# Selective-scan stage with units of two states over a whole 512-step chunk, and two reordered loops behind it

### Which function is being tuned?

```python
dt = softplus(dt_r @ dt_proj_w.T + dt_proj_b)
dA = jnp.exp(dt[..., None] * A)                       # [t, d, n]
dBx = dt[..., None] * Bv[:, :, None, :] * xc[..., None]
def step(h, inps):
    dA_t, dBx_t, C_t = inps
    h = dA_t * h + dBx_t
    y = jnp.einsum('bdn,bn->bd', h, C_t)
    return (h, y)
y = scan(step) + xc * D
return y * silu(z) @ out_proj_w.T
...
v = jnp.einsum('bsd,bhse,hedp->bhsp', x, gv, Wv)      # 16 heads, 8 experts
att = softmax(q @ k.T / 8)
o = att @ v
src2 = jnp.einsum('bhsp,bhse,hepd->bsd', o, go, Wo)
```

### Which lines change?

A unit becomes two states over the whole chunk, so that carries exist from chunk to chunk only. `da_all` becomes one ring of 8 slots. The blocks with B on their diagonals are stored and reloaded by state pair (8 loads per chunk); for the first chunk VectorE and GpSimd build half of them each. C is stored by chunk, so that one row of 1024 values feeds each broadcast load. In the head loop the value projection goes ahead of attention times values, and in the Wo stage's VectorE loop `w_norm` goes ahead of the four `o2_mul`.

```diff
-    NH, NHC, ND0, ND1, NWO = 5, 5, 3, 5, 5
+    NH, NHC, ND, NWO = 5, 5, 8, 5
...
-    diagP = [[mb(f"diagP{p}_{i}", [128, NN * 128], BF16, PAIR[p] + 4 * KB * i) for i in range(2)]
-             for p in range(3)]
+    diagN = mb("diagN", [128, 8 * 1024], BF16, 20 * KB)
...
-    def da_slot(U):
-        di, pos = U // 8, U % 8
-        Q = di * 4 + pos % 4
-        return Q % ND0 if pos < 4 else ND0 + Q % ND1
...
+    def diag_ops(p, sb):
+        o = diag(p, sb).rearrange("p (n c) -> p n c", n=2)
+        idb = bass.AP(c_id[:].tensor, c_id[:].offset, [c_id[:].ap[0], [0, 2], [1, 128]])
+        bcol = bass.AP(c_bT[:].tensor, c_bT[:].offset + sb * 16 + p * 2,
+                       [c_bT[:].ap[0], [1, 2], [0, 128]])
+        return o, idb, bcol
...
-                v.wait_ge(semn["hz"], 4 * (di - DC) + 5)
+                v.wait_ge(semn["hz"], 8 * (di - DC) + 9)
...
-        def carry1(di, half):
-            u0 = 8 * di + 2 * half
-            v.wait_ge(semn["scv"], u0 + 2)
-            o = 16 + 8 * half
-            if u0 % NH == NH - 1:
-                for k in range(2):
-                    hl = h_band[:, ((u0 + k) % NH) * UW + 255:((u0 + k) % NH + 1) * UW:256]
-                    last = v.tensor_tensor(cyT[di % 2][:, o + 4 * k:o + 4 * k + 4], hl,
-                                           a0t[di % 2][:, o + 4 * k:o + 4 * k + 4], op=OP.mult)
-            else:
-                b = (u0 % NH) * UW
-                hl = h_band[:, b + 255:b + 2 * UW:256]
-                last = v.tensor_tensor(cyT[di % 2][:, o:o + 8], hl,
-                                       a0t[di % 2][:, o:o + 8], op=OP.mult)
-            inc(last, "cy")
...
+        v.wait_ge(semn["qc"], QS_CONST)
+        for n2 in range(8):
+            for sb in (0, 1):
+                o, idb, bcol = diag_ops(n2, sb)
+                inc(v.tensor_tensor(o, idb, bcol, op=OP.mult), "dgv")
+        v.memset(da_all[:, 0:ND * UW:512], 0.0)
...
-                if pos == 3:
-                    carry1(di, 0)
-                if pos == 5:
-                    carry1(di, 1)
-                    if di + 1 < NDI:
-                        carry0(di + 1)
-                v.wait_ge(semn["da"], 4 * (di * 4 + pos % 4 + 1))
+                if pos == 5 and di + 1 < NDI:
+                    carry0(di + 1)
+                v.wait_ge(semn["da"], 2 * (U + 1))
                 v.wait_ge(semn["bx"], U + 1)
                 if U >= NH:
                     v.wait_ge(semn["hp"], U - NH + 1)
-                    if (U - NH) % 8 >= 4 and (U - NH) // 8 < NDI - DC:
-                        v.wait_ge(semn["hz"], 4 * ((U - NH) // 8) + (U - NH) % 4 + 2)
-                inc(v.tensor_tensor_scan(hbuf(U), da_all[:, da_slot(U) * UW:(da_slot(U) + 1) * UW],
+                    if (U - NH) // 8 < NDI - DC:
+                        v.wait_ge(semn["hz"], U - NH + 2)
+                inc(v.tensor_tensor_scan(hbuf(U), da_all[:, (U % ND) * UW:(U % ND + 1) * UW],
                                          xbuf(U), zcol[:, 0:1], op0=OP.mult, op1=OP.add), "scv")
...
-        def exps(Q, j):
-            di, n = Q // 4, 4 * (Q % 4) + j
+                s.wait_ge(semn["cy"], di - 1)
+            inc(s.activation(a0t[di % 2][:, 0:16], a0in[:, 0:16], AF.Exp), "a0")
+
+        def exps(U, j):
+            di, n = U // 8, 2 * (U % 8) + j
             if j == 0:
-                if Q % 4 == 0:
+                if U % 8 == 0:
                     s.wait_ge(semn["dts"], di + 1)
-                if Q >= ND1:
-                    s.wait_ge(semn["scv"], max(unit(Q - ND0, 0), unit(Q - ND1, 1)) + 1)
-                elif Q >= ND0:
-                    s.wait_ge(semn["scv"], unit(Q - ND0, 0) + 1)
-            s0, s1 = Q % ND0, ND0 + Q % ND1
-            dst = bass.AP(da_all[:].tensor, da_all[:].offset + s0 * UW + j * 256 + 1,
-                          [da_all[:].ap[0], [(s1 - s0) * UW, 2], [1, 255]])
-            src = bass.AP(dtD[di % 2][:].tensor, dtD[di % 2][:].offset + 1,
-                          [dtD[di % 2][:].ap[0], [256, 2], [1, 255]])
+                if U >= ND:
+                    s.wait_ge(semn["scv"], U - ND + 1)
+            o = (U % ND) * UW + j * 512
             dc = di % DC
-            inc(s.activation(dst, src, AF.Exp, scale=c_A[:, dc * NN + n:dc * NN + n + 1]), "da")
...
-        def h_keep(di, q):
-            u = 8 * di + 4 + q
-            s.wait_ge(semn["scv"], u + 1)
-            o = (u % NH) * UW
-            c = (di % DC) * NN + 4 * q
-            inc(s.copy(hcol[:, c:c + 4], h_band[:, o + 255:o + UW:256]), "hz")
+        def h_keep(W):
+            s.wait_ge(semn["scv"], W + 1)
+            o = (W % NH) * UW
+            c = (W // 8 % DC) * NN + 2 * (W % 8)
+            inc(s.copy(hcol[:, c:c + 2], h_band[:, o + 511:o + UW:512]), "hz")
...
-                    t.wait_ge(semn["dg"], 32)
-                else:
-                    t.wait_ge(semn[f"dgl{h}"], 32 * tc)
+            if di == 0:
+                t.wait_ge(semn["dgv"], 2 * pos + 2)
+                t.wait_ge(semn["dg"], 2 * pos + 2)
+            elif di % DC == 0:
+                t.wait_ge(semn[CBS[pos]], 16 + 32 * tc)
             if U >= 2:
                 t.wait_ge(semn["scv"], U - 1)
-            for sb in range(2):
-                for b in range(2):
-                    o = b * 512 + sb * 128
-                    out = bass.AP(psX[:].tensor, psX[:].offset + (U % 2) * UW + o,
-                                  [psX[:].ap[0], [256, 2], [1, 128]])
-                    c = (4 * q + 2 * b) * 128
-                    t.matmul(out, uT[di % 2][:, (2 * h + sb) * 128:(2 * h + sb + 1) * 128],
-                             diag(tc, 2 * h + sb)[:, c:c + 256], start=(sb == 0), stop=False)
-            t.wait_ge(semn["cy"], 3 * di + 1 + (0 if pos < 4 else 1 if pos < 6 else 2))
-            for b in range(2):
-                o = (U % 2) * UW + b * 512
-                last = t.matmul(psX[:, o:o + 512:256], c_id16[:],
-                                cyT[di % 2][:, 16 * h + 4 * q + 2 * b:16 * h + 4 * q + 2 * b + 2],
+            for sb in range(4):
+                for j in range(2):
+                    o = (U % 2) * UW + j * 512 + sb * 128
+                    t.matmul(psX[:, o:o + 128], uT[di % 2][:, sb * 128:(sb + 1) * 128],
+                             diag(pos, sb)[:, j * 128:(j + 1) * 128], start=(sb == 0), stop=False)
+            if pos == 0:
+                t.wait_ge(semn["cy"], di + 1)
+            for j in range(2):
+                o = (U % 2) * UW + j * 512
+                last = t.matmul(psX[:, o:o + 1], c_id16[:], cyT[di % 2][:, 2 * pos + j:2 * pos + j + 1],
                                 start=False, stop=True)
...
-            di, h = V // 8, (V % 8) // 4
+            di = V // 8
             if V % 8 == 0:
                 t.wait_ge(semn["sd"], di + 1)
             t.wait_ge(semn["hp"], V + 1)
-            for n in range(4):
-                last = t.matmul(psY[:, h * 256:(h + 1) * 256], c_id16[:],
-                                hcD[V % NHC][:, n * 256:(n + 1) * 256],
-                                start=False, stop=(V % 8 == 7 and n == 3))
+            for n in range(2):
+                last = t.matmul(psY[:], c_id16[:], hcD[V % NHC][:, n * 512:(n + 1) * 512],
+                                start=False, stop=(V % 8 == 7 and n == 1))
             inc(last, "ysp")
...
-            for sb in range(4):
-                diag_gp(sb, n2)
+            for sb in (2, 3):
+                o, idb, bcol = diag_ops(n2, sb)
+                inc(gp.tensor_tensor(o, idb, bcol, op=OP.mult), "dg")
         u_mul(1)
...
-            q, h = pos % 4, pos // 4
-            r = d_xpd[32 + 4 * q:33 + 4 * q, :]
-            dma(sync, CBS[pos], cb_sb[:, pos * UW:(pos + 1) * UW].rearrange("p (n w) -> p n w", n=4),
-                bass.AP(r.tensor, r.offset + tc * TW + h * 256, [[0, 128], [S, 4], [1, 256]]))
-
-        def diag_ld(tc, h):
-            if h == 1:
-                sync.wait_ge(semn["bx"], (tc * DC - 1) * 8 + 4)
-            else:
-                sync.wait_ge(semn["dsc"], 16 * 12)
-                if tc >= 2:
-                    i = 4 * (tc - 1) - 1
-                    sync.wait_ge(semn[f"sx{i % 2}"], 16 * (i // 2 + 1))
-                    sync.wait_ge(semn["lns"], 2 * i + 2)
-                    sync.wait_ge(semn["ot"], 16 * (i + 1))
-            for sb in range(2):
-                dma(sync, f"dgl{h}", diag(tc, 2 * h + sb)[:], d_diag[tc * 4 + 2 * h + sb])
+            r = d_cb[tc, 2 * pos:2 * pos + 2, :]
+            dma(sync, CBS[pos], cb_sb[:, pos * UW:(pos + 1) * UW],
+                bass.AP(r.tensor, r.offset, [[0, 128], [1, 1024]]))
+
+        def diag_ld(tc, p):
+            if tc == 1 and p == 0:
+                sync.wait_ge(semn["dsc"], 32 * 12)
+            sync.wait_ge(semn["bx"], (tc * DC - 1) * 8 + p + 1)
+            dma(sync, CBS[p], diagN[:, p * 1024:(p + 1) * 1024], d_diag[tc, p])
 
         def diag_put(blk):
             if blk == 4:
                 sync.wait_ge(semn["dz"], 16 * 12)
```

(125 more changed lines are left out.)

17 lines of the change are left out of this document (2 added, 15 removed).

### What does the profiler show before the change?

One profiled execution on the slowest core, in us unless ns is written; L12 is line 12 of the kernel. 1 busy time (PEld: TensorE's weight loads), 2 busy tenths in 40 slices (PEclk: granted clock), 3 DMA queues, 4 the chain that ended last, 5 costly groups with the idle time before them and its releaser, 6 DMA issues.

```text
span 3845.5 us, 53653 instructions; the slowest of 8 cores (3810.1 to 3845.5 us)
## 1 busy us (share of the span) xinstructions
PE 3102.8 (81%) x16640; PEld 1564.0 (41%) x16640; DVE 2251.9 (59%) x1961; ACT 2044.3 (53%) x3279; POOL 1387.2 (36%) x909
## 2 busy tenths in 40 slices
PE   2946665777677657768889999999989999999998
PEld 1414433444344334445334444444424444444443
DVE  3949998999589968996664444444412222112333
ACT  4437776877577757885546656666680111132211
POOL 0128887888588857886820000000000000100000
PEclk7977776887788878889999999999999999999999
DMA  7322223654656463325461122121024333430111
GB/s 167 66 30 44 40 39 70 153 130 119 124 136 145 116 112 104 99 78 138 137 182 33 22 38 37 29 38 25 19 92 129 90 88 86 127 125 33 44 44 39
DMA packets 187918, 323.82 MB, mean 84 GB/s; under 512 B 61047, under 2 KB 106619, under 8 KB 185662
## 3 DMA queue, kind: packets, MB, share of 16 engines
q1 hardware_dynamic: 158510, 227.19, 22.0%
q0 software_dynamic: 29136, 93.21, 12.7%
HBM read 358.01 MB, written 82.69 MB: 115 GB/s over the span
## 4 chain that ended last, share of the span: by engine, by line
PE 48%; DVE 18%; issue 14%; ACT 8%; DMA 6%; SPq 4%; POOL 1%; DVEq 1%; ACTq 0%; POOLq 0%
PE psOV L1895 10%; DVE h_band L778 8%; PE psW L2079 7%; PE psW L2196 6%; PE psH L2177 6%; PE psOV L1926 5%; PE psS L1907 5%; SPq L201 4%; ACT da_all L817 3%; DVE caccB L453 2%; DMA wzD<-wzb 2%; PE psY L951 2%; DMA oB<-o_st 2%; PE psX L930 2%; PE psO L654 1%
## 5 line engine op out<-in xcount | busy, mean ns | idle before, releaser
L778 DVE TENSOR_TENSOR_SCAN h_band<-da_all,zcol,psX 128x1024 f16<-128x1024 f32 x512 | 1170.6, 2328 | 150.0 <-PE psX L935 147.1
L1030 POOL TENSOR_TENSOR hcD<-h_band,cb_sb 128x1024 f16<-128x1024 f16 x512 | 1079.5, 2125 | 299.6 <-DVE h_band L778 239.6
L817 ACT ACTIVATE da_all<-dtD,c_A 128x510 f32<-128x510 f32 x1024 | 651.4, 708 | 54.4 <-DVE h_band L778 53.7
L1964 ACT ACTIVATE attT<-psS 128x1024 bf16<-128x1024 f32 x512 | 496.0, 1021 | 311.2 <-PE psS L1907 311.0
L930 PE MATMUL psX<-diagP,uT 128*128 128x256 bf16 x2048 | 377.4, 317 | 275.1 <-DVE h_band L778 248.9
L1895 PE MATMUL psOV<-wvR,act_a 128*128 128x512 bf16 x1792 | 425.9, 381 | 0.0
L1844 DVE TENSOR_TENSOR vgt<-psOV,gv_tm 128x512 bf16<-128x512 f32 x224 | 155.0, 692 | 451.6 <-PE psOV L1895 451.6
L930 PEld LDWEIGHTS psX<-diagP,uT 128*128 128x128 bf16 x2048 | 199.3, 109 | 501.1 <-issue 444.0
L951 PE MATMUL psY<-hcD,c_id 128*128 128x256 f16 x2048 | 326.4, 299 | 0.4
L1926 PE MATMUL psOV<-attT,vaug 128*128 128x512 bf16 x1024 | 268.6, 379 | 39.3 <-DVE ost L1856 31.7
L201 POOL DMA_DIRECT2D wvR<-wv x32 | 24.4, 767 | 732.6 <-PE psOV L1895 632.7
(11 more groups left out here) (234 smaller groups left out, 3942.0 us busy)
## 6 DMA issues: line engine op xcount, KB each, us to landing
woD<-woutb SPq DMA_DIRECT2D x156, 256.0 KB, 3.8
gob<-go_sp SPq DMA_DIRECT2D x128, 256.0 KB, 4.0
wzD<-wzb SPq DMA_DIRECT2D x64, 256.0 KB, 3.8
wob<-wo POOLq DMA_DIRECT2D x16, 1024.0 KB, 9.3
wvR<-wv POOLq DMA_DIRECT2D x32, 512.0 KB, 7.4
qw<-woutb SPq DMA_DIRECT2D x36, 256.0 KB, 3.9
qw<-wqkb SPq DMA_DIRECT2D x33, 256.0 KB, 4.2
cb_sb<-xp_d SPq DMA_DIRECT2D x32, 256.0 KB, 19.4
```

What stands on the lines that cost most here:

```text
L778: inc(v.tensor_tensor_scan(hbuf(U), da_all[:, da_slot(U) * UW:(da_slot(U) + 1) * UW], xbuf(U), zcol[:, 0:1], op0=OP.mult, op1=OP.add), "scv")
L817: inc(s.activation(dst, src, AF.Exp, scale=c_A[:, dc * NN + n:dc * NN + n + 1]), "da")
L1030: inc(gp.tensor_tensor(hcD[U % NHC][:], hbuf(U), cb_sb[:, pos * UW:(pos + 1) * UW], op=OP.mult), "hp")
L1964: inc(s.activation(attT[:, o:o + 1024], S_slot(ab), AF.Exp, scale=0.125), "ex")
```

### What were the times without the change?

| what | value |
|---|---|
| median of 3 runs | 3871.72 us (3870.92 to 3875.4) |
| profiled execution, its own time | 3847.24 us |
| its span on the slowest core (core 1) | 3845.5 us |
| spans of the 8 cores | 3810.1 to 3845.5 us |
| mean granted TensorE clock, core 1 | 0.901 |
| busy: PE, DVE, ACT, POOL | 3102.8, 2251.9, 2044.3, 1387.2 us |
| first and last scan start about | 290 and 1775 us |
| DVE busy in 400:500, 500:600, 700:800 us | 100.00, 100.00, 97.31 us |
| DVE busy in 1000:1100, 1400:1500 us | 57.91, 54.52 us |
| PE busy in 2100:2400, 2400:2700 us | 284.69, 287.99 us |

### What was predicted before the run?

The prediction took VectorE to set the scan stage's pace and TensorE to be the limit in the heads. Its terms, -115 - 35 - 12 - 25 + 25 = -162 us, gave 3710 us, 8 in 10 between 3668 and 3758.

### What happened to the run time?

Change in run time: -5.6%.

The changed kernel's time is 0.9443 of the time before (95% interval 0.9347 to 0.9539), which is 3658 us beside 3873.56 us, or 216 us less. The ratio is taken over executions in which both dies ran evenly (3638.15 and 3680.12 us); the median of all four is 3710.09 us. The profiled execution took 3680.12 us, with a span of 3678.3 us on its slowest core (core 7) and 3610.4 to 3678.3 us over the cores.

What follows compares the result with a forecast made beforehand.

Steps and rivals of the forecast that it cites:

- VectorE sets the pace of the scan stage, and the carries wait for GpSimd: Scan stage: VectorE is busy throughout, TensorE waits 248.9 us for scans, and many carries inside a chunk seem to wait for GpSimd.
- All of the 116 us of carries lies on the path: Scan stage: removing the carries inside a chunk from VectorE, 147 tiny operations, shortens the kernel by about 115 us.
- such couplings: Scan stage: GpSimd nearly as long per round as VectorE, ScalarE's doubled carries, TensorE's narrow products and bunched diagonal loads may cost 25 us.
- The chunk ends: Scan stage, chunk ends: C loads with one row per partition issue and land sooner, so q/k weights do too; 35 us less.
- The first scan: Start of the scan stage: GpSimd's diagonals, waited for 17.9 us, are halved and taken pair by pair; 12 us less.
- The value projection ahead of attention: Heads: gives VectorE time for the output normalisation, on which TensorE waits 31.7 us; 25 us less.
- The Wo order: Wo stage: the changed order in its loop was predicted to move nothing.
- Eight narrow products might make TensorE the limit: Scan units: 0.6 us more on 512 units would cost 300 us, ending about 3985 us; chance of any slower result 0.05.

### Why the prediction had the side right and the size too small

The forecast was 162 us less, 3710 us, with a range down to 3668; measured were 216 us less, 3658 us. The main cause of the outcome is no single one. Two stalls of the scan stage that have nothing to do with each other went away: with C stored so that a load reads one run, the kernel before alone took 0.9821 of its time (69 us less), and with the carries inside a chunk left out it alone took 0.9835 (64 us less); with both, 0.965. The remaining 2% are the two reordered loops, 36 and 28 us by the stages, and an earlier first scan, 19 us.

- **VectorE sets the pace of the scan stage, and the carries wait for GpSimd.** Right. In the trace of before, 53 of the 153 carries inside a chunk took over 0.4 us, 104 us in sum, and every one of them ended within 36 ns of the end of a GpSimd product.
- **All of the 116 us of carries lies on the path: 115 us less.** This failed. Left out alone, the carries gave 64 us. Part of the wait only moved: the carry from chunk to chunk, 179 ns in the mean, took 511 ns once no other had waited ahead of it, 21 us more in sum. The rest went into waits for engines close behind, the scans' idle time rising from 55.3 to 96.0 us when the carries were taken out beside short C loads. The forecast gave back 25 us for such couplings, about half of the 51 us by which the term was too large.
- **The chunk ends give 35 us, by sooner C loads and q/k weights.** The mechanism was right and the term was half its size: 69 us. It was sized by the wait that TensorE shows for one group of weights, 49.0 us. But the stalled load held GpSimd too (15.3 us in one go for C itself), and TensorE waited for other weights loaded around it as well (18.0 us for z weights around the chunk ends, nothing with short C loads). The trace before had the whole sum in it: the first rounds of chunks 2, 3 and 4 took 36, 55 and 64 us where a round takes 22, which is 89 us too many, and short C loads took 78 of them away. The four chunks together got 66 us shorter.
- **The first scan comes 12 us sooner.** It came 19 us sooner. C stored in one run, alone, left it where it was (289.4 us beside 289.5), and with the carries left out too it was 292.0. What fits is the diagonals, of which TensorE now needs two of either engine to start instead of all 32 of GpSimd's: its wait for GpSimd's diagonals fell from 17.9 us to 1.2 on core 7. No run changed them alone.
- **The value projection ahead of attention gives 25 us.** 36 us; putting it back cost the same 36. It removed the 31.7 us wait for the normalised output in full.
- **The Wo order moves nothing.** This failed outright: 28 us less, and 31 us back when it was undone. The forecast put the term at nothing and gave no reason. The Wo products' own idle time, 0.5 and 4.2 us in the two large groups, would not have shown it. The transposes that stand among those products waited 23.2 us for the norm, because the norm stood behind a multiply that waited for a DMA.
- **Eight narrow products might make TensorE the limit, the way to end slower.** They did not: 355.7 us for them, 377.4 for the four wide ones. Their weight loads took more, 283.9 us beside 199.3, but run beside the products.

In the scan stage and its start the misses cancel, which is luck: -115 - 35 - 12 + 25 = -137 us were forecast, and the stages show -120 and -19, together -139. What the forecast missed by the stages is in the loops behind it, 64 us where 25 were forecast. The stages sum to 201 us less, which would be 3672 us and inside the range; the timed executions, which differ among themselves by 1.2% in the changed kernel, give 216. Those 15 us have no stage, and the 95% interval of the changed kernel's time, 3621 to 3695 us, reaches into the range.

### What carries over to other kernels?

Before sizing what a change is worth at a periodic boundary, measure the length of each period in the trace and take the excess over the usual one; a single engine's wait for a single load shows only part of it. When two instructions of an in-order queue trade places, look at what each waits for and who waits for its result, not at whether the stage's main products idle: an idle time of 1.5 us per tile (23.2 us over 16 of them) hid in a small group of transposes. And a tiny instruction that is held by another engine's long one is worth less than its duration when the next tiny instruction would be held instead.

### What did the runs show of the hardware?

A VectorE product of 16 columns can take 4.4 us. The timeline of after, core 3:

```profile
495.64 8.38 POOL L991 TENSOR_TENSOR hcD<-h_band,cb_sb 128x1024 f16<-128x1024 f16 x4
...
503.44 4.37 DVE L724 TENSOR_TENSOR cyT<-hcol,a0t 128x16 f16<-128x16 f32 x1
...
504.53 2.13 POOL L991 TENSOR_TENSOR hcD<-h_band,cb_sb 128x1024 f16<-128x1024 f16 x1
506.61 1.16 POOL L968 TENSOR_TENSOR uD<-xc_a,dtD 128x512 bf16<-128x512 bf16 x1
...
507.74 6.81 DVE L764 TENSOR_TENSOR_SCAN h_band<-da_all,zcol,psX 128x1024 f16<-128x1024 f32 x3
```

It starts while GpSimd is in the last of four products (until 504.02), is held through that one and two more, and ends 0.04 us after the last. The 10 of its 64 instances on that core that took over 0.4 us take 31.6 us of its 41.0. All of them end within 0.05 us of the end of a GpSimd product. Another 12 began in the last 0.4 us of one and ended 0.04 to 0.06 us after it, so they had little to wait for. The scans, with one input in PSUM, show no such holds: 2329 ns in the mean and 2348 at most. The Trainium skill, page "SBUF — State Buffer", section "Who interferes with whom", says that a VectorE instruction with two SBUF inputs contends with a GpSimd instruction that reads SBUF. The Trainium skill, page "SBUF — State Buffer", section "Summary: rules for kernel authors", says that the one that comes second is blocked fully until the first has finished. The holds agree with both; but this VectorE instruction was passed over twice, which is more than waiting for the product that ran when it came. Between the first and the second product GpSimd issued a DMA for 0.54 us; an instance of 3.76 us on the same core (from 1123.05) was passed over twice with no DMA in between.

A load of 256 KB that broadcasts 2 KB to each of 128 partitions landed in 19.4, 11.8 and 6.8 us with runs of 512 B, 1 KB and 2 KB, each on the slowest core; over the cores it was 16.5 to 19.4, 11.0 to 14.4 and 5.7 to 8.1 us. The Trainium skill, page "DMA: Bandwidth & Descriptors", section "Specifications", puts the smallest transfer at full rate at 512 B; for these loads, with others in flight, the measurement decides: runs four times as long landed in about a third of the time.
